# Three digits of a tile in one masked shift, stored from bytes by four ScalarE instructions

## What was changed

The word taken from a tile's packed integer now holds three digits. Shifting by 0, 3 or 6 bits and masking with bits 0 to 2, 9 to 11 and 18 to 20 leaves digits w, w + 3 and w + 6 in bytes 0, 1 and 2 of an int32, two bits further up in each byte at most. So `take_digits` has three instructions a tile (512, 384 and 384 columns) and all three stand at the start of tile t. `digits` holds one tile's three words, and the next tile's are taken when all stores of this one are done.

`store_digits` has four instructions: for byte lane 0, 1 and 2 one that reads that byte of each word (every fourth byte) of three, three and two words, 3 x 3 x 128, 3 x 3 x 128 and 2 x 3 x 128 elements, and scales by 1, 1/2 and 1/4, and one for the 25th block (128). They stand together at the head of ACT's steps of a tile.

```diff
-SHARES = ((0, 1, 2), (3, 4, 5), (6, 7))
-LEAST = len(SHARES)
+LEAST = 3
...
+WORDS = 3
+LANES = 3
+STORES = LANES + 1
+MASK = sum(((1 << BITS) - 1) << (BITS * WORDS * lane) for lane in range(LANES))
...
-    digits = place(r, "digits", [P, PLANES], i32)
+    digits = place(r, "digits", [P, WORDS, TURNED], i32)
...
-            def take_digits(t, some):
+            def take_digits(t):
 
                 dve.wait_ge(sem("packedT_in"), t + 1)
-                for f in some:
-                    dve.wait_ge(sem("digits_stored"), t * DIGITS + (f + 1 + DIGITS - RING))
-                    at, n = plane(f)
-                    v.tensor_scalar(digits[:, at:at + n], packedT[:, 0:n], BITS * f, (1 << BITS) - 1, ALU.logical_shift_right,
+                dve.wait_ge(sem("digits_stored"), t * STORES + STORES)
+                for word in range(WORDS):
+                    n = MAIN if word else TURNED
+                    v.tensor_scalar(digits[:, word, 0:n], packedT[:, 0:n], BITS * word, MASK, ALU.logical_shift_right,
                                     ALU.bitwise_and).then_inc(sem("digits_taken"), 1)
...
-                    edge_rows(t + n, (LAG + n) % 2, lambda i: take_digits(t + n - LAG, SHARES[i]))
+                    edge_rows(t + n, (LAG + n) % 2, lambda i: i or take_digits(t + n - LAG))
...
-            def store_digits(t, w, some=range(DIGITS)):
-                for f in some:
-                    act.wait_ge(sem("digits_taken"), t * DIGITS + f + 1)
-                    at, n = plane(f)
-                    a.activation(AT[:, f:f + n // P * DIGITS - DIGITS + 1:DIGITS, ds(t * P, w)],
-                                 digits[:, at:at + n].rearrange("p (g m) -> p g m", m=P)[:, :, 0:w], ACT.Copy,
-                                 accum_out=count[:, ds(t, 1), f:f + 1].rearrange("p a b -> p (a b)")).then_inc(sem("digits_stored"), 1)
+            def store_digits(t, w):
+                digit_bytes = digits[:, :, :].bitcast(u8).rearrange("p f (g m k) -> p f g m k", m=P, k=4)
+                for lane in range(LANES):
+                    n = min(WORDS, DIGITS - WORDS * lane)
+                    act.wait_ge(sem("digits_taken"), t * WORDS + n)
+                    a.activation(AT[:, 0:TILES - 1, ds(t * P, w)].rearrange("p (g f) m -> p f g m", f=DIGITS)[:, WORDS * lane:WORDS * lane + n, :, :],
+                                 digit_bytes[:, 0:n, 0:GROUPS, 0:w, lane], ACT.Copy, scale=2.0 ** (8 * lane - BITS * WORDS * lane),
+                                 accum_out=count[:, ds(t, 1), lane:lane + 1].rearrange("p a b -> p (a b)")).then_inc(sem("digits_stored"), 1)
+                a.activation(AT[:, TILES - 1, ds(t * P, w)], digit_bytes[:, 0, GROUPS, 0:w, 0], ACT.Copy,
+                             accum_out=count[:, ds(t, 1), LANES:LANES + 1].rearrange("p a b -> p (a b)")).then_inc(sem("digits_stored"), 1)
...
             def tile_steps(t, par):
 
                 if not isinstance(t, int) or t >= LAG:
-                    for share in SHARES:
-                        store_digits(t - LAG, P, share)
+                    store_digits(t - LAG, P)
```

More of the change, by code:

```diff
@@ L46 @@
 ROW = WIDE + -WIDE % 4
-RING = 4
-PLANES = TURNED + (RING - 1) * MAIN
+WORDS = 3
+LANES = 3
+STORES = LANES + 1
+MASK = sum(((1 << BITS) - 1) << (BITS * WORDS * lane) for lane in range(LANES))
+assert WORDS * LANES >= DIGITS and BITS * WORDS * LANES <= 27 and MASK < 1 << 24
+assert all(8 * lane <= BITS * WORDS * lane and BITS * WORDS * lane + BITS <= 8 * lane + 8 for lane in range(LANES))
 PAD_DST = 4000
@@ L63, in graph_kernel @@
     fp32, bf16, fp16 = mybir.dt.float32, mybir.dt.bfloat16, mybir.dt.float16
-    i32, u32 = mybir.dt.int32, mybir.dt.uint32
+    i32, u32, u8 = mybir.dt.int32, mybir.dt.uint32, mybir.dt.uint8
     ALU, ACT, AX = mybir.AluOpType, mybir.ActivationFunctionType, mybir.AxisListType
-    SIZE = {fp32: 4, i32: 4, u32: 4, bf16: 2, fp16: 2}
+    SIZE = {u8: 1, fp32: 4, i32: 4, u32: 4, bf16: 2, fp16: 2}
     ds = bass.ds
@@ L141, in graph_kernel @@
     c_stage = sb("c_stage", [P, 4, NTYPE], fp32)
-    count = sb("count", [P, TILES, DIGITS], fp32)
+    count = sb("count", [P, TILES, STORES], fp32)
     ident = sb("ident", [P, P], fp32)
@@ L263, in general_rows @@
             return call
-        def plane(f):
-            at = f % RING
-            return (TURNED + (at - 1) * MAIN if at else 0, MAIN if f else TURNED)
         def is_dense(t):
@@ L319, in x_load @@
                 if q == 1:
-                    sp.wait_ge(sem("digits_stored"), (TILES + 1) * DIGITS)
+                    sp.wait_ge(sem("digits_stored"), (TILES + 1) * STORES)
                 elif q == 3:
@@ L640, in sum_out @@
                 v.tensor_copy(s_at(q)[:, :], PS[:, bank, :]).then_inc(sem("sums_out"), 1)
-            take_digits(TILES - 3, range(DIGITS))
+            take_digits(TILES - 3)
             dve.wait_ge(sem("tiles_summed"), TILES)
@@ L645, in _ @@
                 sum_out(q)
-            take_digits(TILES - 2, range(DIGITS))
-            take_digits(TILES - 1, range(DIGITS))
-            dve.wait_ge(sem("digits_stored"), (TILES + 1) * DIGITS)
+            take_digits(TILES - 2)
+            take_digits(TILES - 1)
+            dve.wait_ge(sem("digits_stored"), (TILES + 1) * STORES)
             v.tensor_reduce(verdict[:, :], count[:, :, :], AX.XY, ALU.add).then_inc(sem("verdict_set"), 1)
@@ L820, in early_sum @@
             def early_sum(q, j0, j1):
-                pe.wait_ge(sem("digits_stored"), (4 * q + 5) * DIGITS)
+                pe.wait_ge(sem("digits_stored"), (4 * q + 5) * STORES)
                 if j0 == 0:
@@ L1010, in agg @@
                     between[share]()
-            pe.wait_ge(sem("digits_stored"), (TILES + 1) * DIGITS)
+            pe.wait_ge(sem("digits_stored"), (TILES + 1) * STORES)
             pe.wait_ge(sem("types_ready"), 1)
@@ L1209, in packedT_in @@
                 act.wait_ge(sem("turned"), t + 1)
-                act.wait_ge(sem("digits_taken"), t * DIGITS)
+                act.wait_ge(sem("digits_taken"), t * WORDS)
                 a.activation(packedT[:, :], PS[:, 4, :], ACT.Copy).then_inc(sem("packedT_in"), 1)
-            def store_digits(t, w, some=range(DIGITS)):
-                for f in some:
-                    act.wait_ge(sem("digits_taken"), t * DIGITS + f + 1)
-                    at, n = plane(f)
-                    a.activation(AT[:, f:f + n // P * DIGITS - DIGITS + 1:DIGITS, ds(t * P, w)],
-                                 digits[:, at:at + n].rearrange("p (g m) -> p g m", m=P)[:, :, 0:w], ACT.Copy,
-                                 accum_out=count[:, ds(t, 1), f:f + 1].rearrange("p a b -> p (a b)")).then_inc(sem("digits_stored"), 1)
+            def store_digits(t, w):
[8 more added lines that the diff above has]
+                             accum_out=count[:, ds(t, 1), LANES:LANES + 1].rearrange("p a b -> p (a b)")).then_inc(sem("digits_stored"), 1)
             for c in range(NC + 1):
@@ L1226, in _ @@
                 a.activation(xp[0:rows, 4 * c:4 * c + k, 0, :], xstage[0:rows, 4 * c:4 * c + k, :], ACT.Copy).then_inc(sem("x_hi"), 1)
-            act.sem_inc(sem("digits_stored"), DIGITS)
+            act.sem_inc(sem("digits_stored"), STORES)
             act.wait_ge(sem("keys_set"), 1)
```

## What the kernel has to compute

```
src_h = h[src] @ W_msg.T + b_msg
emb = edge_embed[jnp.clip(edge_type, 0, NUM_EDGE_TYPES)]
messages = jax.ops.segment_sum(src_h + emb, dst, num_segments=num_nodes)
h_new = _gru_cell(messages, h, W_ih, W_hh, b_ih, b_hh)
x = _layernorm(x + h_new)
# two layers of: h @ w_self + mean over neighbours(h) @ w_neigh + b, with a relu between
x = _layernorm(x + L1(x))
```

## Where the time went without the edit

| | |
|---|---|
| runs, us | 783.27, 783.52, 784.06 (median 783.52) |
| the profiled execution, us | 783.98 |
| its span in the trace, us | 782.2 |
| granted TensorE clock, mean | 0.971 of 2.4 GHz |
| PE, DVE, ACT, POOL busy, us | 673.8, 505.3, 272.9, 159.9 |
| build of `AT` with its last digits | up to about 434 us of the span |

### Its profile

The page is one execution under the profiler, slowest core; times in us unless marked ns, Lnnn a source line. Parts: engine busy times, 40 slices in busy tenths (PEclk is TensorE's granted clock), DMA queues, the critical chain, the costliest instruction groups (busy, mean ns, idle before and its releaser), DMA issues.

```text
span 782.2 us, 15765 instructions
## 1 busy us (share of the span) xinstructions
PE 673.8 (86%) x3184; PEld 317.7 (41%) x3184; DVE 505.3 (65%) x1614; ACT 272.9 (35%) x701; POOL 159.9 (20%) x339
## 2 busy tenths in 40 slices
PE   2777777777888989999988999967999999999995
PEld 0222222222333433434333444433555555766663
DVE  7999969999899999999997245661111111034434
ACT  3665552223333534544458325451101112100000
POOL 2454324232222222222220002221001111100000
PEclk9999978999999999999999999989999999999998
DMA  5000000000000000000001011101001110121110
GB/s 152 0 0 0 1 0 1 0 0 1 0 1 0 1 1 0 1 1 1 1 0 52 28 34 34 41 15 44 27 14 40 40 40 28 58 70 41 53 45 16
DMA packets 29312, 17.25 MB, mean 22 GB/s; under 512 B 1737, under 2 KB 28101, under 8 KB 29278
## 3 DMA queue, kind: packets, MB, share of 16 engines
q1 hardware_dynamic: 29278, 16.78, 7.3%
HBM read 10.36 MB, written 6.42 MB: 21 GB/s over the span
## 4 chain that ended last, share of the span: by engine, by line
PE 53%; DVE 25%; issue 10%; DVEq 7%; ACT 3%; DMA 1%; POOL 0%; ACTq 0%; POOLq 0%; SPq 0%
DVE S L585 12%; PE PS L938 11%; PE PS L1175 10%; PE PS L867 9%; PE PS L828 5%; DVE D L579 4%; PE PS L1106 3%; DVE digits L574 3%; DVEq L585 2%; PE PS L999 2%; PE PS L1140 2%; DVEq L606 1%; PE PS L1094 1%; PE PS L1095 1%; ACT AT L1217 1%
## 5 line engine op out<-in xcount | busy, mean ns | idle before, releaser
L867 PE MATMUL PS<-S,D 128*128 128x449 bf16 x786 | 222.8, 368 | 61.3 <-DVE S L585 54.4
L585 DVE TENSOR_SCALAR S<-iota_h,src_col,src_w 128x440 bf16<-128x440 f16 x747 | 250.6, 388 | 0.0
L1217 ACT ACTIVATE AT<-digits 128x512 int32 (+5 forms) x200 | 103.7, 519 | 174.1 <-DVE digits L574 174.1
L867 PEld LDWEIGHTS PS<-S,D 128*128 128x128 bf16 x786 | 75.7, 96 | 208.1 <-DVE S L585 184.6
L438 POOL COPY S<-T 128x27 bf16 (+1 forms) x264 | 109.7, 417 | 241.0 <-PE PS L867 227.1
L579 DVE TENSOR_TENSOR D<-iota_t,dst 128x384 bf16<-128x384 f16 x262 | 91.3, 349 | 12.8 <-PE PS L867 12.1
L828 PE MATMUL PS<-AT,xp 128*128 128x512 bf16 x375 | 89.4, 379 | 0.8 <-ACT Cn L1206 0.8
L938 PE MATMUL PS<-AT,x1p 128*128 (+2 forms) x450 | 86.1, 348 | 0.2 <-issue 0.2
L1175 PE MATMUL PS<-xp,AT 128*128 128x384 bf16 (+1 forms) x525 | 85.6, 326 | 0.0
L574 DVE TENSOR_SCALAR digits<-packedT 128x512 int32<-128x512 int32 (+1 forms) x200 | 62.0, 360 | 11.0 <-ACT packedT L1211 9.3
L1175 PEld LDWEIGHTS PS<-xp,AT 128*128 (+2 forms) x525 | 51.5, 98 | 33.9 <-issue 0.3
(11 more groups left out here) (155 smaller groups left out, 620.0 us busy)
## 6 DMA issues: line engine op xcount, KB each, us to landing
slot<-x_rows SPq DMA_DIRECT2D x12, 256.0 KB, 3.0
xstage<-x SPq DMA_DIRECT2D x6, 256.0 KB, 5.3
x_rows<-slot SPq DMA_DIRECT2D x6, 256.0 KB, 2.2
y_rows<-slot SPq DMA_DIRECT2D x6, 256.0 KB, 2.2
res_rows<-slot SPq DMA_DIRECT2D x6, 256.0 KB, 2.5
slot<-res_rows SPq DMA_DIRECT2D x6, 256.0 KB, 2.8
out_rows<-slot SPq DMA_DIRECT2D x6, 256.0 KB, 2.2
slot<-xT SPq DMA_DIRECT2D x3, 256.0 KB, 2.7
```

Source lines behind the costliest of these rows:

```text
L585: v.tensor_scalar(S[:, u, 0:SPAN], iota_h[:, :], src_col[:, ds(c0 + u, 1)], src_w[:, ds(c0 + u, 1)], ALU.is_equal, ALU.mult).then_inc(sem( ...
L867: mm(PS[:, par, 0:WIDE], ring[:, u, :], S[:, u, 0:WIDE], start=opens and u == 0, stop=last).then_inc(sem("tiles_summed" if last else "item ...
L1217: a.activation(AT[:, f:f + n // P * DIGITS - DIGITS + 1:DIGITS, ds(t * P, w)], digits[:, at:at + n].rearrange("p (g m) -> p g m", m=P)[:, ...
```

## On the chip

New time over old: 0.9721, so faster.

| | before | after |
|---|---|---|
| median of the runs, us | 783.79 (783.27 to 789.83) | 763.24 (762.92 to 763.73) |
| profiled execution, us | 783.98 | 762.92 |
| its span, us | 782.2 | 761.2 |
| granted TensorE clock, mean | 0.971 | 0.985 |
| DVE, ACT, PE busy, us | 505.3, 272.9, 673.8 | 469.3, 249.4, 663.8 |

Faster; the ratio is 0.9721, interval 0.9674 to 0.9769. One run of the kernel before took 789.83, which widens the interval and pulls the ratio down; the medians alone give 763.24 / 783.79 = 0.974. The spans differ by 21.0 us, against 17.9 in the sum. All of it lies ahead of the copy of the fifth sum (it starts at 434.49 us before and at 413.50 after); behind that 347.7 us remain in both traces.

What follows compares the result with a forecast made beforehand. DVE was taken to bound tiles without pieces, PE's own list those with pieces. Gains 8.0 + 8.3 + 0.9 + 0.7 = 17.9 us off 783.98 gave 766.1, forecast as 765.6 for the median, range 763 to 769.

Steps and rivals of the forecast that it cites:

- Five digits in the tiles without pieces: Tiles 3 to 6, 23, 24: PE waits for DVE, so removing five digits gains 1.34 us each, 8.0 in all.
- Tiles with pieces: Tiles 7 to 22: PE's own list limits the gain to 0.67 us in 12 tiles, 0.07 in four, together 8.3.
- Words at no cost: Tile start: the three words end before PE's first pass releases the next D, costing nothing; without that cover, 0.97 us.
- The stores: ACT's four stores a tile take 3.5 us, where eight take 4.15, at the int32 price per element.
- The end: Behind tile 24: earlier `packedT` gains 0.5 us and less waiting for the count 0.4, together 0.9.
- The clock: Starts in tiles 3 to 6: shorter PE pauses spare some lower-clock stretches, 0 to about 2.2 us, taken as 0.7.
- all of it shows: Rival: DVE bounds tiles 3 to 24, gain 29.5 us, 31.1 with end and clock, time 752.4; chance 0.07.
- Nothing shows in tiles 7 to 22: Rival: PE's 0.44 us pause ahead of the first pass stays; gain 8.0 + 0.9, time 774.6; chance 0.12.
- both rivals on bytes: ACT's byte reads cost twice per element, 771.8 us, chance 0.11; or three times, slowing the loop, 791 us, chance 0.05.
- the change does not do what it says: Rival: inexact mask or scale makes counts miss 100000; the general path runs, adding some 6 ms; chance 0.02.

Runs made afterwards that it cites:

- Before with fill: Kernel before, with idle matmuls on PE where it pauses for DVE in tiles 3 to 6, 23 and 24; 780.73 us, ratio 0.9911.
- two back: Changed kernel with two idle DVE reductions a tile added between the halves of the last batch; 770.34 us, ratio 0.9787.

## Afterwards

### Why the prediction was off by what it was

The forecast was 765.6 us and the measured median is 763.24; the gain was put at 17.9, and between the two traces it is 21.0. So the time lies at the lower end of the range from 763 to 769, and one term lies outside its own.

**Five digits in the tiles without pieces: right.** Where the clock stands at the same level in both traces, tile 6 gained 1.43 and tile 23 1.37, for 1.34 forecast; two of the five put back cost 0.55 there.

**Tiles with pieces: right.** 0.71 each (8.80 less 3 x 0.08, over 12) for 0.67, and about 0.08 for 0.07 with 9 matmuls. The mechanism, an entry read only behind the last S, was tested by itself: read ahead in the kernel before, it frees 0.47 us a tile; in the kernel after, nothing. With 0.55 in all this is the second error of the sum. Of the twelve tiles with six-matmul pieces only seven take the 10.3 that the prediction expected of all; tiles 8, 9, 10, 12 and 14 are longer, 12.62 to 14.98, with about the same gain.

**Words at no cost: right, with a narrower cover.** DVE still waits 0.95 for PE behind them with pieces, 0.19 without. That the words and their single buffer cost nothing holds only for words taken together at the start, which the sum had not said: spread over the tile, they make the kernel some 61 us slower than the changed one (824.74 against 763.24 and 763.77 in its own sets of runs) and 37 us slower than the kernel before.

**The stores: right.** 1.16, 1.15, 0.83 and 0.29, in all 3.43 for 3.5. The Trainium skill (ScalarE: Activation LUTs, What ACT_TABLE_LOAD costs) gives 0.833 ns an element and an overlap of about 93 ns of one instruction with the next; the trace agrees, for bytes too, with 0.32 us between 1152 and 768 elements, and rows that start 0.09 to 0.10 ahead of the end of the one before.

**The end: right.** From tile 24's last half to the copy of the fifth sum 20.33 became 19.29, 1.04 for 0.9. Some 0.67 of it lies where the wait for `packedT` was (0.5 forecast), 0.32 ahead of the last 15 matmuls (0.4 forecast).

**The clock: this is the step that failed.** "Shorter pauses at a tile's end can spare some of these starts or none: 0 to about 4 x 0.56 = 2.2; I take 0.7." What the sum left to it measured about 2.9: 1.00 in tiles 3 to 6, 1.27 in tile 7, 0.03 in tile 23 and 0.57 in tile 24. The mechanism was right; the size was wrong in two ways. I had counted the starts of tiles 3 to 6 alone, and the lower clock also stood at the starts of tiles 7 and 24. And I had priced each at DVE's wait of 0.56, but in tile 7 PE's own list sets the pace, with an early piece of six matmuls behind the first pass, so that 1.27 of the slowdown was on the path. Before with fill shows that this is the clock: with DVE's work unchanged tiles 4, 5, 7 and 24 lost 0.57, 0.56, 1.27 and 0.56, together 2.96. Tile 3 goes the other way. It gained 1.01 and not 1.34, since the changed kernel spends 3.4 us of it at the lower clock and the kernel before 2.7. So the clock gave 2.6, and some 0.25 (0.10 of it in tile 6, at the higher clock in both) has no shown cause. With 2.9 in place of 0.7 the sum is 20.1; with the 0.55 of the tiles with pieces, 0.14 of the end and 0.17 ahead of tile 3 it is the measured 21.0, but for rounding.

**The rivals.** Of "all of it shows" 8.8 of 15 x 1.34 = 20.1 arrived in tiles 8 to 22. The rule that the prediction cites for it (the Trainium skill, VectorE: DVE Perf Modes, Rules for kernel authors: fewer DVE operations) holds in the tiles where PE waits for DVE, and there in full; two back shows instructions on DVE that cost nothing. "Nothing shows in tiles 7 to 22" and both rivals on bytes are refuted by the rows above, and so is that the change does not do what it says.

What stays open: why the kernel before spends more time at the lower clock in some runs and on some chips than in others. Its runs show that it does (mean 0.960 to 0.973), not why. Nor is it shown why the clock falls behind some of PE's pauses and not behind others of the same length.

### What to carry to other kernels

Work taken from a nearly saturated engine is worth, in each kind of tile, what the other engine's own list does not cover: read the pause ahead of the next dependent instruction in one tile of each kind, not the busy share of the stretch. Where the pauses of PE that go away stand ahead of a stretch at the lower clock, price that stretch too, at every start where the trace shows it, and by the engine that sets the pace there. And before work that one instruction reads as a whole is spread out, ask when its reader can begin, and what stands behind that reader on its engine.

### What the runs showed that I had not expected

Pauses of about 1 us can cost a second time: at four tile starts a stretch of 3.4 us at half the clock stood behind them, worth 0.56 where DVE sets the pace and 1.27 where PE does. Idle matmuls in these pauses alone made the kernel 6.7 us faster. Two more DVE instructions a tile cost 2.5 us in one run and 5.9 to 7.4 in others, with the granted clock, it seems, as the difference. And ACT reads bytes that lie four apart, scales them and accumulates at the price of int32 (0.63 us for 512 and 0.35 for 192 in both forms).
